# Both layer norms' inverse square roots move from GpSimd to VectorE

**Trace summary.** One profiled execution on the slowest core, in us unless ns is written; L12 is line 12 of the kernel. 1 busy time (PEld: TensorE's weight loads), 2 busy tenths in 40 slices (PEclk: granted clock), 3 DMA queues, 4 the chain that ended last, 5 costly groups with the idle time before them and its releaser, 6 DMA issues.

```text
span 772.6 us, 11444 instructions
## 1 busy us (share of the span) xinstructions
PE 496.9 (64%) x3212; PEld 414.6 (54%) x3212; DVE 444.8 (58%) x1803; ACT 329.9 (43%) x930; POOL 398.9 (52%) x426
## 2 busy tenths in 40 slices
PE   2786777776777754112069877788879787879500
PEld 2454555544445432011059776777879687778500
DVE  6468777777777778520044524566667663356632
ACT  2464444444444422110027744567666662465400
POOL 2014655555555657777700244545555455555674
PEclk9968555555555555556569957879897978887655
DMA  6612332332332333331125433445455555543421
GB/s 189 221 69 90 117 107 104 105 106 102 106 105 92 109 113 140 116 116 55 53 68 155 137 99 103 119 128 149 130 144 139 144 154 156 153 132 107 123 65 48
DMA packets 98703, 90.19 MB, mean 117 GB/s; under 512 B 10576, under 2 KB 85456, under 8 KB 98640
## 3 DMA queue, kind: packets, MB, share of 16 engines
q1 hardware_dynamic: 85232, 63.99, 26.9%
q0 software_dynamic: 12288, 25.19, 11.9%
q10 hardware_dynamic: 1120, 0.28, 0.2%
HBM read 41.19 MB, written 48.23 MB: 116 GB/s over the span
## 4 chain that ended last, share of the span: by engine, by line
issue 26%; PE 23%; POOL 23%; another core or an unknown queue 14%; ACT 9%; DVE 2%; ACTq 2%; DMA 0%; POOLq 0%; DVEq 0%
POOL old_pages L473 17%; PE bank_s L1187 12%; PE bank_q L1187 3%; PE bank_s L1183 3%; PE bank_o L1187 2%; ACT d_now L534 2%; POOL empty L515 2%; POOL rstd L466 2%; ACT gu_now L534 2%; ACT pxt L534 2%; POOL p_t L515 1%; ACTq L534 1%; ACT s_act L687 1%; PE bank_r L1187 1%
## 5 line engine op out<-in xcount | busy, mean ns | idle before, releaser
L473 POOL DMA_INDIRECT old_pages<-xn,place_i x156 | 160.7, 1030 | 57.1 <-issue 45.8
L1187 PE MATMUL bank_s<-pxt,gu_now 128*128 128x64 f32 x768 | 113.6, 311 | 45.9 <-issue 22.8
L515 POOL DMA_INDIRECT p_t<-old_results,place_i x84 | 79.7, 949 | 118.8 <-ACT s_act L687 83.8
L1139 DVE TENSOR_TENSOR h_t<-bank_s,s_act 64x256 f32<-64x256 f32 x128 | 54.6, 427 | 149.8 <-ACT s_act L687 129.8
L1187 PEld LDWEIGHTS bank_s<-pxt,gu_now 128*128 128x128 f32 x768 | 108.9, 226 | 52.8 <-ACT pxt L534 27.7
L515 POOL DMA_INDIRECT empty<-old_results,place_i x72 | 68.2, 947 | 63.6 <-issue 33.6
L687 ACT ACTIVATE s_act<-bank_s 64x512 f32<-64x512 f32 x64 | 37.8, 590 | 101.0 <-remote 69.7
L466 POOL TENSOR_TENSOR rstd<-ve,minus_half 128x4 f32<-128x4 f32 (+1 forms) x21 | 18.6, 884 | 99.7 <-DVE ve L950 96.9
L1187 PE MATMUL bank_s<-pxt,w_gu 128*128 128x64 f32 x256 | 34.8, 294 | 48.7 <-ACT pxt L534 48.7
L1187 PEld LDWEIGHTS bank_s<-pxt,w_gu 128*128 128x128 f32 x256 | 33.4, 210 | 49.9 <-ACT pxt L534 49.7
L1183 PE MATMUL bank_s<-ident,pg 128*128 128x128 f32 x256 | 47.7, 318 | 18.9 <-DMA pg<-old_pages 18.9
(11 more groups left out here) (177 smaller groups left out, 1078.6 us busy)
## 6 DMA issues: line engine op xcount, KB each, us to landing
pg<-old_pages SPq DMA_DIRECT2D x47, 256.0 KB
old_results<-y_s SPq DMA_DIRECT2D x47, 256.0 KB
old_pages<-empty SPq DMA_DIRECT2D x15, 768.0 KB
pg<-new_pages SPq DMA_DIRECT2D x17, 256.0 KB
new_results<-y_s SPq DMA_DIRECT2D x17, 256.0 KB
w_gu<-in_expert_gu SPq DMA_DIRECT2D x16, 256.0 KB
w_d<-in_expert_d SPq DMA_DIRECT2D x31, 128.0 KB
new_pages<-empty SPq DMA_DIRECT2D x5, 768.0 KB
```

Source lines behind the costliest of these rows:

```text
L473: pool.indirect_dma_start(out=(new_pages if n >= SPLIT else old_pages)[:, :], out_offset=bass.IndirectOffsetOnAxis(ap=place_i[:, TPB * n + ...
L515: pool.indirect_dma_start(out=ys[n % YS_SLOTS][:, k, :], out_offset=None, in_=done, in_offset=bass.IndirectOffsetOnAxis(ap=place_i[:, n, k ...
L1139: dve.tensor_tensor(h_t[q % 2][h * INTER:(h + 1) * INTER, :, h, :], gu_ps[q % 2][INTER:2 * INTER, :].rearrange("p (g h t) -> p g h t", g=Q ...
L1187: return pe.matmul(dst, w, v, start=True, stop=True)
```

**Timings so far.**

- time, median of 3 runs (lowest to highest): 775.48 us (770.09 to 776.1)
- the profiled execution, its time and its span: 774.33 us, 772.6 us
- mean granted TensorE clock, share of full speed: 0.694
- busy: PE, DVE, ACT, POOL: 496.9, 444.8, 329.9, 398.9 us
- 80 to 160 us: DVE busy, POOL busy, granted clock: 61.14 us, 49.54 us, 0.50
- 350 to 400 us: PE busy, DVE busy, POOL busy: 8.13 us, 7.98 us, 26.80 us
- scatters of old pages (L473), mean and number: 1030 ns, 156
- rstd by GpSimd (L466), mean and number; idle before: 884 ns, 21; 99.7 us

**Computes.**

```python
def _layernorm(x, axis=-1, eps=1e-05):
    m = jnp.mean(x, axis=axis, keepdims=True)
    v = jnp.var(x, axis=axis, keepdims=True)
    return (x - m) / jnp.sqrt(v + eps)
...
x = x + xattn(_layernorm(x), ctx_768)   # 16 heads of 8, 64 keys
x = x + moe_ffn(_layernorm(x))          # sigmoid scores, 4 of 8 groups, top 6 of 64 experts, width 64
```

**Patch.** VectorE computes 1/sqrt(v + eps) itself: a first value from the bits of v, a third-order step and a Newton step, ten instructions in a chain with a wait behind each, where it had one. GpSimd's power and the semaphores between the two engines go, and with them GpSimd's wait for the variances between its scatters; the guards of the double buffers of rstd move to VectorE. The order of the scatters is the same.

```diff
-            pool.memset(minus_half[:, :], -0.5).then_inc(made, 1)
...
@@ -454,17 +455,6 @@
             for i in range(VBUFS):
                 pool.memset(v_s[i][:, :, :], 0.0).then_inc(values_zeroed, 1)
 
-            def inverse_deviations(b):
-
-                part = norms(b)
-                pool.wait_ge(ve_done, b + 4)
-                if b >= FIRST_BODY + 2:
-                    if on(b + 3):
-                        pool.wait_ge(xn_ready, TPB * (b + 2))
-                    if b >= 4:
-                        pool.wait_ge(xn2_ready, TPB * (b - 3))
-                pool.tensor_tensor(rstd[b % 2][:, part], ve[:, part], minus_half[:, part], ALU.pow).then_inc(rstd_done, 1)
-
             def scatter(n, t, k):
                 if t == 0 and k == 0:
                     pool.wait_ge(place_ready, n + 1)
@@ -485,8 +475,6 @@
 
             for b in range(FIRST_BODY - 1, BODIES_END):
                 scatters(sent_by(b - 1), sent_by(b))
-                if any_norm(b + 1):
-                    inverse_deviations(b + 1)
             scatters(sent_by(BODIES_END - 1), B * A_BATCH)
 
             def beat(step):
@@ -938,21 +926,39 @@
                     dve.wait_ge(mv1_done, TPB * n)
                 stats(n, t, st1, st1_done)
 
-            def deviations(b):
+            def inverse_deviations(b):
 
                 part = norms(b)
+                steps = iter(range(ROOT_STEPS * (b + 3) + 1, ROOT_STEPS * (b + 4) + 1))
+
+                def step(ins):
+                    ins.then_inc(rooted, 1)
+                    dve.wait_ge(rooted, next(steps))
+
+                v, y, c, q, r = ve[:, part], root[:, part], root_c[:, part], root_q[:, part], root_r[:, part]
                 if on(b + 3):
                     dve.wait_ge(mv1_done, TPB * (b + 4))
                 if on(b - 2):
                     dve.wait_ge(mv2_done, TPB * (b - 1))
-                if b > FIRST_BODY:
-                    dve.wait_ge(rstd_done, b + 3)
-                dve.tensor_scalar(ve[:, part], mv[:, part, 1], EPS, None, ALU.add).then_inc(ve_done, 1)
+                if b >= FIRST_BODY + 2:
+                    if on(b + 1):
+                        dve.wait_ge(xn_ready, TPB * (b + 2))
+                    if b >= 4:
+                        dve.wait_ge(xn2_ready, TPB * (b - 3))
+                step(dve.tensor_scalar(v, mv[:, part, 1], EPS, None, ALU.add))
+                step(dve.tensor_scalar(y.bitcast(I32), v.bitcast(I32), -0.5, float(ROOT_BITS), ALU.mult, ALU.add))
+                step(dve.tensor_tensor(q, y, y, ALU.mult))
+                step(dve.tensor_tensor(c, q, v, ALU.mult))
+                step(dve.scalar_tensor_tensor(out=q, in0=c, scalar=0.375, in1=c, op0=ALU.mult, op1=ALU.mult))
+                step(dve.scalar_tensor_tensor(out=r, in0=c, scalar=-1.25, in1=q, op0=ALU.mult, op1=ALU.add))
+                step(dve.scalar_tensor_tensor(out=y, in0=r, scalar=1.875, in1=y, op0=ALU.add, op1=ALU.mult))
+                step(dve.scalar_tensor_tensor(out=q, in0=y, scalar=-0.5, in1=y, op0=ALU.mult, op1=ALU.mult))
+                step(dve.tensor_tensor(c, q, v, ALU.mult))
+                step(dve.scalar_tensor_tensor(out=rstd[b % 2][:, part], in0=c, scalar=1.5, in1=y, op0=ALU.add, op1=ALU.mult))
 
             def shifts(b):
 
                 part = norms(b)
-                dve.wait_ge(rstd_done, b + 4)
                 dve.scalar_tensor_tensor(out=nmr[b % 2][:, part], in0=mv[:, part, 0], scalar=-1.0, in1=rstd[b % 2][:, part],
                                          op0=ALU.mult, op1=ALU.mult).then_inc(nmr_done, 1)
 
@@ -1024,13 +1030,13 @@
                 if any_norm(b + 1):
-                    deviations(b + 1)
+                    inverse_deviations(b + 1)
```

More of the change, by code:

```diff
@@ L83 @@
 UPFRONT = 5
-MADE = 9
+MADE = 8
+ROOT_STEPS = 10
+ROOT_BITS = 0x5F3759DF
 XN2_SLOTS = 6
@@ L148, in build @@
         bkm_s = sb("bkm_s", [P, HR])
-        minus_half = sb("minus_half", [P, 2 * TPB])
+        root, root_c, root_q, root_r = [sb(f"root{i}", [P, 2 * TPB]) for i in range(4)]
         empty = sb("empty", [P, FILL, D])
@@ L239, in build @@
         st1_done, mv1_done, st2_done, mv2_done = sem("st1_done"), sem("mv1_done"), sem("st2_done"), sem("mv2_done")
-        ve_done, rstd_done, nmr_done = sem("ve_done"), sem("rstd_done"), sem("nmr_done")
+        rooted, nmr_done = sem("rooted"), sem("nmr_done")
         xn_ready, xt_done, xts_ready = sem("xn_ready"), sem("xt_done"), sem("xts_ready")
@@ L1032, in _ @@
             aggregate(st1, mv1, mv1_done)
-            deviations(FIRST_BODY)
+            inverse_deviations(FIRST_BODY)
             dve.tensor_copy(before_h[:, :], before[:, :])
```

**Outcome.** The kernel now needs 6.0% more time.

The change made the kernel slower: 821.56 us median of 10 runs against 774.35 us, ratio 1.060 (95% interval 1.056 to 1.065). The profiled execution has a span of 825.6 us (before: 772.6 us); it took 827.36 us, 0.7% above the median, which is little beside the 53 us that are read from it.

A forecast was written before the change was run, and what follows sets the result against it. The prediction took the end of the attention stage, set by the last scatters, to decide: bodies shift 22 us later, but without a backlog the next stage starts 10 us earlier, 775.5 - 10 = 765.5 us, between 744 and 788 us.

The forecast's parts named there:

- GpSimd, once it need not wait for the variances, would simply start each batch's scatters as soon as their places are there: Attention stage: without its power (1.04 us) and variance wait, GpSimd's last 36 scatters end at about 373 instead of 385 us.
- The wait of 4.92 us: Attention bodies: GpSimd's wait for the variances, once per body, said to hold back its scatters; the change removes it.
- the ten steps on VectorE cost about 20 us: Attention loop: nine added dependent steps of 0.20 us delay the maxima by about 1.8 us, 20 us over 13 full bodies.
- the term of 1.5 us a body: Attention loop: VectorE's longer chain adds about 1.5 us to each of 13 full bodies, its short rank wait absorbing some.
- the backlog of scatters at the end goes: End of attention stage: without a backlog, 36 scatters (45 us) follow batch 13's places at 328 us, ending at about 373 us.
- shift of 22 us: Attention stage: bodies finish 22 us later, 20 us from the full bodies and perhaps 2 us from earlier ones.
- start of the next stage 10 us earlier: Stage behind attention: starts about 10 us earlier, late places of batch 15 taking back some 2 us; itself unchanged.
- the expert stage starts just behind the last scatter: End of attention: ScalarE's first routed activation, held 38.80 us, was taken to be released when the scatters end.
- The other side that the prediction named: Stall tied to attention's end, or last places stall as now: 22 us come nearly whole, 795 us; slower by over 1%: 0.25.

**Why the prediction was wrong.**

The prediction said 765.5 us (744 to 788 us), faster; the measured 821.56 us lies far outside, on the other side.

**The step that failed: that GpSimd, once it need not wait for the variances, would simply start each batch's scatters as soon as their places are there, and finish earlier.** The prediction took an unbroken run of scatters inside a body to cost the other engines nothing. In the changed kernel GpSimd sends twelve scatters without a pause, and the signal that ScalarE's copy of the transposed x waits for comes only when the run is over: TensorE's transposes end at 154.98 us, 9.0 us into the run, and the copy starts at 162.96 us, 8.0 us later and 2.16 us behind the end of the run's last scatter. The places of the next batch depend on that copy's followers, and the next scatters on those places, so each full body is one run of scatters and one tail in turn, 25.4 us where it was 19.2 us. The bodies finish 87.3 us later, where the prediction had 22 us. That is the main cause, and the runs show it from both sides. With GpSimd's stop put back and the roots left on VectorE the kernel took 793.5 us, a ratio to the kernel before of 1.012 instead of 1.060. With a pause of 2.4 us in the middle of each batch's scatters, filled with memsets and waiting for no other engine, it took 756.6 us, a ratio of 0.966; with one memset of 0.1 us in that place 829.3 us, 1.058. So what holds ScalarE is that GpSimd has been sending for long without a pause when the signal falls due, and not that GpSimd is busy; a pause of 2.4 us is enough to prevent it. The wait of 4.92 us that the prediction counted as loss did that work in the kernel before: there the run of ten scatters begins behind it, at 150.02 us, the transposes end at 150.18 us, and the copy starts at 150.22 us. A wait for VectorE's roots ahead of the second half of each batch, 773.0 us and a ratio of 0.986, fits this too, as the signal fell in the pause that it made.

**That the ten steps on VectorE cost about 20 us: the size of a step was right, the place was not.** Each takes 0.20 us, and the maxima start 2.03 us behind ve. But in the changed kernel they run while the scatters are being sent, beside the loop that counts: with only two of the ten steps left the kernel took 825.8 us, a ratio of 1.054, as good as unchanged. With the stop back and all ten steps kept, the nine full bodies without a long wait take 19.4 us each on average instead of 19.1 us, so the term of 1.5 us a body measured 0.2 us. Most of the 1.2% by which that kernel is slower is one early body of 25.9 us, in which twelve scatters left without a stop.

**That the backlog of scatters at the end goes: right.** From the last attention add to ScalarE's first routed activation there are 47.9 us instead of 82.7 us, 34.8 us less; the prediction's shift of 22 us and start of the next stage 10 us earlier make it 32 us. It was outweighed by the 87.3 us by which the bodies finish later.

**That the expert stage starts just behind the last scatter: right in both kernels, but it is no need, and the prediction took the tie as it stood.** The activation follows the start of the last scatter by 7.5 us before and by 5.5 us after (438.77 and 444.29 us). But it does not need the last scatters: in the kernel with the pauses of 2.4 us it starts at 352.52 us, while scatters go on to 381 us. The stall of 38.80 us in the kernel before reads as the same hold, over its uninterrupted last scatters: the products that the activation waits for ended at 350.21 us, and it started at 391.86 us, 6.6 us behind the end of the last scatter.

```profile
348.31 1.90 PE L1187 MATMUL bank_s<-pxt,w_gu 128*128 128x64 f32 x16
```

The prediction saw the stall end with the scatters and did not ask what the same thing would do inside a body.

**The other side that the prediction named** (the shift of the bodies comes through whole, 795 us) had the sign but not the cause, and was 27 us short.

What stays open is what is held. In the kernel before, at the end of its attention stage, VectorE's dependent steps start late while GpSimd sends, and independent ones do not. The timeline of that stretch:

```profile
331.66 0.23 DVE L868 SCALAR_TENSOR_TENSOR opens<-filled_to,full 128x64 f32<-128x64 f32 x1 [1.81 <-remote]
...
333.07 0.23 DVE L868 SCALAR_TENSOR_TENSOR opens<-filled_to,opens 128x64 f32<-128x64 f32 x1 [1.19 <-DVE opens L868]
...
334.46 0.23 DVE L868 SCALAR_TENSOR_TENSOR opens<-filled_to,opens 128x64 f32<-128x64 f32 x1 [1.17 <-DVE opens L868]
...
335.86 0.35 DVE L873 TENSOR_TENSOR_SCAN next_page<-opens,next_page,zeros 128x64 f32<-128x64 f32 x1 [1.17 <-DVE opens L868]
336.13 0.20 DVE L874 SCALAR_TENSOR_TENSOR fill<-opens,filled_to 128x64 f32<-128x64 f32 x1
```

The second to the fourth line each depend on the one before and follow it by 1.4 us, though these steps are 0.23 us long; the last depends on the third and not on the fourth, and starts 0.27 us behind the fourth. So the work itself is not slower; what tells that it is done reads as late. Whether that is the semaphore's update, the acknowledgement of the write, or something in front of both, no run here separates. Nor is it shown which signals are held and when: in the changed kernel VectorE's ten steps ran 0.20 us apart beside the scatters (153.31 to 155.30 us), and in the kernel with the pauses of 2.4 us the first routed activation came 4.5 us behind its products (348.04 and 352.52 us) with GpSimd still sending, so the end of a run is not the only thing that ends a hold.

**What to carry to other kernels.**

An engine that sends descriptors is not free for the others just because its instructions touch nothing of theirs: before a wait is taken out of a stream of GpSimd's indirect DMAs, look at whether waits elsewhere end about 2 us behind a run of them. If they do, try a pause within the run; here the kernel took 756.6 us with a pause of 2.4 us after six scatters of each batch and 829.3 us with a memset of 0.1 us in its place (785.2 us before the change). And a stall that ends with another engine's stream is a sign of what a longer stream would do in the middle of the kernel.

**What the runs showed of the hardware.**

- Unbroken sending of indirect DMAs by GpSimd (one every 1.26 us) holds up what other engines wait for. In a body of the changed kernel ScalarE's copy started 8.0 us after TensorE's transposes had ended, 2.16 us behind a run of twelve; at the end of the stage in the kernel before, an activation started 41.7 us after its products, 6.6 us behind the last scatter. In the kernel with pauses an add of VectorE started 2.6 us after its product, 1.3 us into a pause. A memset of 0.1 us between two scatters leaves the waits as they are (up to 11.4 us).
- The DMA engines are not the limit in these stretches: from 149.75 to 162.96 us, run and hold, their share is 0.13.
- The end of a scatter in the trace is not the end of its transfer. The view of the DMA queues of the kernel after, from 161.2 to 161.6 us (packets, MB, share of 16 engines), shows data of the run whose last scatter ended at 160.80 us:

```profile
q0 software_dynamic: 24, 0.07, 40.2%
```

The Trainium skill says of this in "Perfetto Trace Analysis", DMA Instruction - SWDGE (GPSIMD), that the profiler's end is the end of descriptor generation and not of the data movement. By that, the trace agrees: the data moves 0.4 us and more behind the end. In "DMA: Bandwidth & Descriptors", Anatomy of one DMA - SWDGE (gpsimd) path, the Trainium skill puts a fixed cost of about 2.0 us on one such DMA, most of it for the confirmation that the data has landed; the release 2.16 us behind the last scatter lies near it, but no run here shows that the two are the same thing.
